# The first attention's queries: from a stage of their own to steps between its groups

## What was changed

`first_queries` goes. `attention0` gets the tokens and the query weights and makes the queries itself, for two batches (a pair, 112 rows) at a time, in every second batch's even unit, between its groups of the first step; the pair's moments, inverse root and normalisation stand in steps 1 to 3 of the even unit of the batch before. The inverse root is three Newton steps on VectorE (DVE) from a guess by integer operations, where before ScalarE (ACT) had a square root. The scaling of the transposed rows goes from DVE to ACT. Each pair's parts are stored with 12 transfers of 112 tokens a row, where a chunk's 12 had 448. At the start the rows and query weights are loaded first, then the key and value weights, then the contexts. A function `attention`, which nothing called, is deleted as well.

```diff
@@ -793,6 +157,10 @@
         weights = [(w_sb[:, :, 0, :], wk.rearrange("(k p) n -> p k n", p=128)),
                    (w_sb[:, :, 1, :], wv.rearrange("(k p) n -> p k n", p=128)),
-                   (bk_sb[:], bk[:]), (ident[:], ident_d[:])]
+                   (bk_sb[:], bk[:])]
+        query_weights = [(ident[:], ident_d[:]), (lw[:], ln_w[:]), (lb[:], ln_b[:]), (bq_sb[:], bq[:]),
+                         (wq_sb[:], wq.rearrange("(k p) n -> p k n", p=128))]
+
+        def pairs_at(i, b, ahead):
+            p, odd = divmod(PB * i + b + ahead, 2)
+            return (p,) if odd == 0 and 0 <= p < PAIRS else ()
+
+        def store_queries(eng, p, units):
+            eng.wait_ge(s_qs, p + 1)
+            for u in units:
+                for r in range(6):
+                    eng.dma_start(q_rows[u, r, :, :, p * S:(p + 1) * S],
+                                  q_parts[p % 2][:, Q_PART[r], u, :]).then_inc(s_qst[p % 2], 16)
...
@@ -836,18 +219,31 @@
                              bias_row[(w // 2) % 2][:].unsqueeze(1).to_broadcast([1, HU, LK])).then_inc(s_stack[s], 16)
                 for r in range(6):
                     sp.dma_start(stack_k[s][r:96:6, :, 0:LK], k_parts[u][:, K_PART[r], :]).then_inc(s_stack[s], 16)
+                sp.wait_ge(s_qst[(n // 2) % 2], STORED * (n // 4 + 1))
                 sp.dma_start(stack_q[s][0:96, :, :],
                              q_stack[u, :, :, bass.ds(n * LQ, LQ)]).then_inc(s_stack[s], 16)
 
-            load_ctx(0, 0)
+            def load_x(p):
+                sp.dma_start(x_in[p % 2][0:S], x_d[p * S:(p + 1) * S, :]).then_inc(s_x[p % 2], 16)
+
+            load_x(0)
+            for dst, src in query_weights:
+                sp.dma_start(dst, src).then_inc(s_qw, 16)
             for dst, src in weights:
                 sp.dma_start(dst, src).then_inc(s_weights, 16)
+            load_ctx(0, 0)
+            load_x(1)
             load_ctx(1, 1)
             sp.wait_ge(s_init, MEMSETS)
             sp.wait_ge(s_ones, 64)
 
             def body(i):
                 for b in range(PB):
+                    for p in pairs_at(i, b, 3):
+                        store_queries(sp, p, range(1 if p == 0 else 2))
+                        if p + 2 < PAIRS:
+                            sp.wait_ge(s_xn, p + 1)
+                            load_x(p + 2)
                     if batch_in(i, b + 3) and not (isinstance(i, int) and PB * i + b + 3 < 2):
...
+            def scale_columns(p):
+                act.wait_ge(s_qw, 16 * len(query_weights))
+                act.wait_ge(s_xp, p + 1)
+                for kt in range(KT):
+                    nc.scalar.activation(x_t[:, kt, :], pj[:, kt * S:(kt + 1) * S], ACT.Identity,
+                                         bias=lb[:, kt:kt + 1], scale=lw[:, kt:kt + 1]).then_inc(s_xt, 1)
...
@@ -923,6 +326,11 @@
                 for v in range(UPI):
                     b, u = v // 2, v % 2
                     for ss in range(NSS):
+                        if u == 0 and ss == 0:
+                            for p in pairs_at(i, b, 3):
+                                scale_columns(p)
+                        if u == 0 and ss == 1 and pairs_at(i, b, 3) == (0,):
+                            store_queries(act, 0, range(1, 2))
...
@@ -951,14 +359,66 @@
+            def row_moments(p):
+                dve.wait_ge(s_x[p % 2], 16 * (p // 2 + 1))
+                step(nc.vector.bn_stats(stats[0:S], x_in[p % 2][0:S]))
+                dve.wait_ge(s_dv, steps[0])
+                step(nc.vector.bn_aggr(aggr[0:S], stats[0:S]))
+                dve.wait_ge(s_dv, steps[0])
+
+            def inverse_root():
+                step(nc.vector.tensor_scalar(scaled[0:S], aggr[0:S, 1:2], ly.eps, ROOT_SCALE, ALU.add, ALU.mult))
+                dve.wait_ge(s_dv, steps[0])
+                step(nc.vector.tensor_scalar(rstd[0:S].bitcast(I32), scaled[0:S].bitcast(I32), 1, None,
+                                             ALU.logical_shift_right))
+                dve.wait_ge(s_dv, steps[0])
+                step(nc.vector.tensor_scalar(rstd[0:S].bitcast(I32), rstd[0:S].bitcast(I32), -1, ROOT_GUESS, ALU.mult,
+                                             ALU.add))
+                dve.wait_ge(s_dv, steps[0])
+                for three in (3.0, 12.0, 768.0):
+                    step(nc.vector.tensor_scalar(square[0:S], rstd[0:S], rstd[0:S, 0:1], scaled[0:S, 0:1], ALU.mult,
+                                                 ALU.mult))
+                    dve.wait_ge(s_dv, steps[0])
+                    step(nc.vector.tensor_scalar(rstd[0:S], square[0:S], -three, rstd[0:S, 0:1], ALU.add, ALU.mult))
+                    dve.wait_ge(s_dv, steps[0])
+
+            def normalize_rows(p):
+                wait(dve, s_xp, p)
+                nc.vector.tensor_scalar(x_n[0:S], x_in[p % 2][0:S], aggr[0:S, 0:1], rstd[0:S, 0:1], ALU.subtract,
+                                        ALU.mult).then_inc(s_xn, 1)
+
+            def split_queries(p):
+                parts, src = q_parts[p % 2], pj[:, 0:KT * S].rearrange("p (k t) -> p k t", k=KT)
+                dve.wait_ge(s_qp, p + 1)
+                wait(dve, s_qst[p % 2], STORED * (p // 2))
+                for m in range(KT):
+                    nc.vector.tensor_scalar(q32[:, m, :], src[:, m, :], bq_sb[:, m:m + 1], ly.scale, ALU.add,
+                                            ALU.mult).then_inc(s_q32, 1)
+                    nc.vector.tensor_scalar(parts[:, 0, m, :], src[:, m, :], bq_sb[:, m:m + 1], ly.scale, ALU.add,
+                                            ALU.mult).then_inc(s_q32, 1)
+                dve.wait_ge(s_q32, 4 * (p + 1))
+                step(nc.vector.tensor_tensor(q_rest[:], q32[:], parts[:, 0], ALU.subtract))
+                step(nc.vector.tensor_tensor(parts[:, 1], q32[:], parts[:, 0], ALU.subtract))
+                dve.wait_ge(s_dv, steps[0])
+                nc.vector.tensor_tensor(parts[:, 2], q_rest[:], parts[:, 1], ALU.subtract).then_inc(s_qs, 1)
+
+            row_moments(0)
+            inverse_root()
+            normalize_rows(0)
+            dve.wait_ge(s_qw, 16 * len(query_weights))
             nc.vector.tensor_copy(identb[:], ident[:]).then_inc(s_identb, 1)
...
@@ -990,6 +450,16 @@
                             copy_keys(i, b, K_AT[ss, BEHIND_MAX])
                         if pair == 3 and unit_in(i, w):
                             split_max(i, w)
+                        if u == 0 and ss == 0:
+                            for p in pairs_at(i, b, 3):
+                                split_queries(p)
+                        for p in pairs_at(i, b, 4):
+                            if u == 0 and ss == 1 and p > 0:
+                                row_moments(p)
+                            if u == 0 and ss == 2 and p > 0:
+                                inverse_root()
+                            if u == 0 and ss == 3 and p > 0:
+                                normalize_rows(p)
                         for at in (BEHIND_EXP, BEHIND_PV):
                             if u == 1 and (ss, at) in K_AT and batch_in(i, b + 2):
                                 copy_keys(i, b, K_AT[ss, at])
@@ -1055,6 +525,8 @@
                 batch = PB * i + b + 1
                 if n == 0:
                     wait(pe, s_kd, 6 * (batch + 1))
+                    for p in pairs_at(i, b, 3):
+                        pe.wait_ge(s_q32, 4 * (p + 1))
                 else:
...
@@ -1069,6 +541,9 @@
                 batch = PB * i + b + 2
                 if n == 0:
                     wait(pe, s_vd, 6 * batch)
+                    if batch == 0:
+                        pe.wait_ge(s_weights, 16 * len(weights))
+                        pe.wait_ge(s_q32, 4)
...
+            def transpose_tokens(p):
+                wait(pe, s_kd, 6 * (2 * p - 1))
+                pe.wait_ge(s_xn, p + 1)
+                for kt in range(KT):
+                    mm = nc.tensor.transpose(pj[:, kt * S:(kt + 1) * S], x_n[0:S, kt * 128:(kt + 1) * 128], ident[0:S, 0:S])
+                mm.then_inc(s_xp, 1)
+
+            def project_queries(p):
+                pe.wait_ge(s_xt, 2 * (p + 1))
+                for m in range(KT):
+                    for kt in range(KT):
+                        mm = nc.tensor.matmul(pj[:, m * S:(m + 1) * S], wq_sb[:, kt, m * 128:(m + 1) * 128], x_t[:, kt, :],
+                                              start=(kt == 0), stop=(kt == KT - 1))
+                mm.then_inc(s_qp, 1)
...
@@ -1093,9 +583,14 @@
                         if unit_in(i, w):
                             max_scores(i, w, pair)
                         project(i, v, (ss, BEHIND_MAX))
+                        queries = pairs_at(i, v // 2, 3) if v % 2 == 0 and ss == 0 else ()
+                        for p in queries:
+                            transpose_tokens(p)
                         if unit_in(i, v):
                             for j in range(3):
                                 exp_scores(i, v, 3 * ss + j)
```

(149 more changed lines are left out.)

650 lines of the change are left out of this document (removed).

## The computation

```python
x = layer_norm(hidden_states, ln1_w, ln1_b)
q = (x @ q_w + q_b).reshape(B, LQ, H, HD).transpose(0, 2, 1, 3)
k = (encoder_hidden_states @ k_w + k_b).reshape(B, LK, H, HD).transpose(0, 2, 1, 3)
v = (encoder_hidden_states @ v_w + v_b).reshape(B, LK, H, HD).transpose(0, 2, 1, 3)
scores = jnp.einsum('bhqd,bhkd->bhqk', q, k) * scale
scores = jnp.where(mask, scores, mask_value)
out = jnp.einsum('bhqk,bhkd->bhqd', jax.nn.softmax(scores, axis=-1), v)
...
```

## The kernel as it stood

| | us |
|---|---|
| median of 3 runs (lowest to highest) | 3291.38 (3288.92 to 3295.18) |
| the profiled execution, its own time | 3297.73 |
| the profiled execution, its span | 3295.9 |

### Profiler output for the unedited kernel

The page is one execution under the profiler, slowest core; times in us unless marked ns, Lnnn a source line. Parts: engine busy times, 40 slices in busy tenths (PEclk is TensorE's granted clock), DMA queues, the critical chain, the costliest instruction groups (busy, mean ns, idle before and its releaser), DMA issues.

```text
span 3295.9 us, 105884 instructions
## 1 busy us (share of the span) xinstructions
PE 3046.0 (92%) x43840; PEld 1912.1 (58%) x43840; DVE 2078.6 (63%) x5324; ACT 1532.5 (46%) x3511; POOL 1518.6 (46%) x1442
## 2 busy tenths in 40 slices
PE   2799999999999999945999999999999999999998
PEld 1466666666666666633566666666666666666555
DVE  5344444444444444423777887788778877888786
ACT  0133333333333333321555555556555655555555
POOL 0555555555555555505344453445354535453540
PEclk7999999999999999976999999999999999999999
DMA  5777777777777676651333343433333333333331
GB/s 132 155 164 166 165 161 164 162 163 166 165 165 164 153 163 160 145 136 48 99 84 101 96 112 85 112 89 109 88 109 95 103 95 105 92 102 95 100 76 35
DMA packets 304438, 402.33 MB, mean 122 GB/s; under 512 B 187884, under 2 KB 207212, under 8 KB 303960
## 3 DMA queue, kind: packets, MB, share of 16 engines
q1 hardware_dynamic: 278736, 384.83, 47.7%
q10 hardware_dynamic: 25224, 10.74, 1.6%
HBM read 150.05 MB, written 16.52 MB: 51 GB/s over the span
## 4 chain that ended last, share of the span: by engine, by line
PE 38%; DVE 12%; SPq 3%; issue 1%; ACTq 1%; DMA 1%; ACT 0%; POOL 0%; DVEq 0%
DVE a_mx L1580 8%; PE a_pv L1791 8%; PE a_ex L1766 7%; PE a_mx L1750 6%; PE a_ex L1769 6%; PE a_pj L1803 4%; PE a_pj L1833 3%; PE a_pj L1840 2%; SPq L1298 2%; PE a_pj L1821 1%; DVE a_pair_max L1580 1%; SPq L1283 1%; DVE a_act_t L1638 1%; PE a_ex L1778 1%; DVE a_act_t L1644 1%
## 5 line engine op out<-in xcount | busy, mean ns | idle before, releaser
L1580 DVE CUSTOM_DVE_ANT_0 a_mx<-a_mx,a_mask_f 128x500 f32<-128x500 f32 x1536 | 1000.3, 708 | 317.6 <-PE a_mx L1750 315.7
L1467 ACT ACTIVATE a_probs<-a_ex 128x448 f32<-128x448 f32 x1536 | 724.2, 545 | 491.5 <-PE a_ex L1769 489.9
L987 DVE TENSOR_REDUCE a_neg_max<-a_mx 128x1 f32<-128x1500 f32 x256 | 440.5, 1721 | 505.7 <-PE a_mx L1012 505.7
L1769 PE MATMUL a_ex<-a_stack_q,a_stack_k 112*128 112x224 bf16 (+1 forms) x3072 | 550.9, 260 | 0.0
L935 ACT ACTIVATE a_probs<-a_ex 128x448 f32<-128x448 f32 x768 | 363.3, 549 | 399.0 <-PE a_ex L1024 399.0
L1766 PE MATMUL a_ex<-a_i,a_stack_m 120*128 120x448 bf16 x1536 | 547.3, 356 | 0.0
L1365 POOL TENSOR_SCALAR a_mask_f<-a_mask_f 128x1500 f32<-128x1500 f32 x32 | 127.5, 3986 | 706.7 <-DMA a_mask_f<-in_amask 706.6
L1078 PE MATMUL a_pj<-a_ctxt,a_w_sb 128*128 128x512 f32 (+1 forms) x768 | 375.5, 612 | 44.8 <-DVE a_identb L956 38.1
L1064 PE MATMUL a_pj<-a_w_sb,a_ctxt 128*128 128x256 f32 (+1 forms) x1536 | 384.9, 393 | 5.9 <-ACT a_v_sb L919 2.7
L1769 PEld LDWEIGHTS a_ex<-a_stack_q,a_stack_k 112*128 112x128 bf16 (+1 forms) x3072 | 301.7, 98 | 144.1 <-issue 0.7
L1750 PE MATMUL a_mx<-a_stack_k,a_stack_q 48*128 48x500 bf16 x1536 | 342.9, 380 | 38.9 <-DVE a_pair_max L1580 35.4
(11 more groups left out here) (132 smaller groups left out, 3837.1 us busy)
## 6 DMA issues: line engine op xcount, KB each, us to landing
a_stack_k<-a_k_parts SPq DMA_DIRECT2D x384, 375.0 KB
a_ctxt<-in_ctx_t SPq DMA_DIRECT2D x64, 1500.0 KB, 6.6
a_stack_k<-a_mask_p SPq DMA_DIRECT2D x256, 164.1 KB
a_stack_k<-a_k_parts SPq DMA_DIRECT2D x1536, 23.4 KB
a_mask_f<-in_amask SPq DMA_DIRECT2D x64, 328.1 KB
a_kmask<-in_kmask SPq DMA_DIRECT2D x32, 187.5 KB, 7.6
a_stack_q<-q_stack SPq DMA_DIRECT2D x64, 84.0 KB
q_stack<-a_q_parts SPq DMA_DIRECT2D x192, 28.0 KB, 1.9
```

The costliest lines, as they stand in the source:

```text
L987: nc.vector.tensor_reduce(neg_max[w % 2][:, pair:pair + 1], mx[:, :, 0:CH], AX.XY, ALU.max, negate=True).then_inc(s_mxd, 1)
L1467: nc.scalar.activation(probs[t % NP][:], ex[slot % 3][:, 0:COLS], ACT.Exp).then_inc(s_exp, 1)
L1580: nc.vector.tensor_tensor_reduce(out=mx[j][:, 0:CH], in0=mx[j][:, 0:CH], in1=mask_f[x][:, c * CH:(c + 1) * CH], scale=1.0, scalar=-3.40282 ...
L1769: mm = nc.tensor.matmul(dst[:, g * 4 * LQ:(g + 1) * 4 * LQ], stack_k[s][0:ROWS_EXP[g], g, keys], stack_q[s][0:ROWS_EXP[g], 4 * g:4 * g + 4 ...
```

## A guess before measuring

The prediction took PE to limit attention0 (288.4 us busy of 300). It summed 3291.4 - 61.5 (start) + 3 (pipeline) + 29 (pairs) + 1 (stores) = 3263 us and predicted 3262 us, range 3244 to 3280.

## On the chip

| us | before | after |
|---|---|---|
| median | 3293.28 (4 runs, 3288.92 to 3299.49) | 3270.58 (4 runs, 3267.29 to 3276.05) |
| profiled execution's span | 3295.9 | 3274.3 |

What follows compares the result with a forecast made beforehand.

Steps and rivals of the forecast that it cites:

- the gain at the start: Start of attention0: first key projection about 61.5 us earlier, less some 3 us for pairs 0 and 1 in the pipeline.
- the term of the loop: Inside attention0's loop: PE's query work adds about 29 us for 15 pairs, at 1.9 us a pair.
- The start of the keys: Start of attention0: first key projection at 25 to 28 us instead of 87.98, the first pair's queries ready before the context.
- The cost of the pipeline at the start: Start of attention0: pairs 0 and 1 pass from engine to engine with nothing else to do, some 3 us lost.
- The cost of a pair on TensorE: PE in attention0: two transposes of 0.2 us, eight passes bound by 0.19 us weight loads; 1.9 us a pair.
- 29 us for the pairs: Loop of attention0: PE's time for the 15 pairs made inside, at 1.9 us each, adds about 29 us.
- The short stores: Query stores in attention0: four times the rows at a quarter length, queues 72% busy, a batch of slack; 1 us.
- The way to a slower kernel: Pairs stop PE at bank pj, short stores delay stack loads: over 4 us more a pair, about 3325 us; slower 0.03.
- VectorE and ScalarE work hides: Inside attention0: the queries' VectorE and ScalarE work, some 5 us for 80 us of attention, hides behind PE.

## Afterwards

### Why the prediction was right in the whole, and where steps missed

The forecast was 3262 us with a range of 3244 to 3280; measured were 3270.6. The main cause of the outcome is that the separate stage ahead of the first attention is gone: its first key projection starts at 27.24 us for 87.98. With the query work of all but the first two pairs and its stores left out of the loop as well, the kernel took 3247.6 us for 3293.5 before, 45.9 us less (with the stores kept, 3238.5 us, 54.9 less). Making the queries inside the loop takes part of this back: 30 batches took 1245.3 us before, 1275.3 and 1267.1 us in two executions of the kernel after, and 1245.4 with the queries not made. So the gain was forecast at 28.5 us and measured at 22.7 by the medians. The direction and the rough size were right; the gain at the start was put too high (61.5 less 3 us, where the profiles show 51.0 at the first reduction of the second batch), and the term of the loop came out by luck.

- **The start of the keys** was put at 25 to 28 us, from the delay between the first load and the first key projection of before. It came at 27.24 us. The number was right, but not the reason that the first pair's queries would be ready before the context. The query weights took 17.6 us to land, the pair's transposes began only at 21.17 us, and the last wait of the first key projection was for the split of the queries, at 27.1 us, with the context there at 22.9 and its mask at 26.7.
- **The cost of the pipeline at the start**, 3 us, was mis-sized. From the first key projection to the first score for a maximum it cost 8.1 us, and at the first reduction of the second batch 60.7 had become 51.0 us. The second pair's steps stand between the keys and the values (the second key projection waited 2.40 us for VectorE, 0.93 before), and the low clock reaches further into this work: 0.83 over that stretch for 0.87.
- **The cost of a pair on TensorE** was put at 1.9 us, with each of the eight passes of the projection bound by its weight load of 0.19 us, and counted for 15 pairs. This is the step that failed. In the timeline the eight passes of one pair took 1.15 us in the loop, 0.14 us each, though each weight load is still recorded with 0.19 us; an undisturbed batch with a pair is 1.17 us longer than one without (41.66 for 40.49 us), and 14 pairs are made in the 30 batches. So the term was 16.4 us and not 29. The loads overlap one another and the products. The Trainium skill (TensorE: Matmul & The Clock Gate, section Architectural detail) says that a product can begin before its weight load is complete; the trace agrees: in such a pair each product's record begins before the end of its load's.
- **29 us for the pairs** came out close all the same, by luck: a second cost that the sum left out made up for the first. The stretch grew by 30.0 us in the profiled execution, 13.6 more than the pairs. TensorE's gaps are 8.3 us longer in all (30.2 us for 21.9), and three more places at half clock are an estimated 5.1 us. The same program in another execution grew by 21.8 us, 5.4 more than the pairs, with 3.5 us of gaps and one place more than before. So the extra is 5 to 14 us and differs from one execution to the next.
- **The short stores** were taken for 1 us. Leaving them out changed nothing: 3272.1 us for 3270.6, and with no query work the 30 batches took 1245.6 us without them and 1245.4 with them. The Trainium skill (DMA: Bandwidth & Descriptors, Specifications) wants 512 bytes or more for full rate, and these rows have 112 x 2 = 224 bytes; the runs show that it doesn't matter here, with a batch of slack.
- **The way to a slower kernel**, a stop at the bank `pj` of over 4 us a pair, didn't come. A pair waited 0.3 us there for ScalarE.
- **VectorE and ScalarE work hides**, as forecast: TensorE's waits for the two don't grow in sum. For ScalarE it helps that the root left it. With the square root on ScalarE again the kernel took 3277.8 us, 7 us more with intervals that overlap, and in its trace TensorE waited 15.9 us for exponentials behind two table loads of 1.28 us a pair.

What stays open is why some of these places have a gap and most have none, and so how much of the 5 to 14 us belongs to the query work. The gaps stand multiples of 256 of TensorE's instructions apart, at each of them TensorE goes on 1.2 to 2.0 us after a 16 KiB packet of the queue for instructions has landed, and nearly all come while the transfer engines are full. That fits a wait for instructions; a run that moves the places is missing.

### What to carry to other kernels

A stage that the rest waits for costs its whole length, its barrier and the loads behind it; the same work between the groups of a loop that TensorE limits costs TensorE's own time and little else, if every hand-over has a step of slack. Price that time by the difference of two undisturbed iterations, not by adding the lengths of records that overlap, and add something for what an already full loop does irregularly, here 5 to 14 us in 1250. Run the same program twice before a difference of this size is explained. Before work goes on ScalarE between exponentials, look whether it brings table loads with it. And count the instructions of a variant that adds some: if the count hasn't changed, the variant is the old kernel.

### What the runs showed of the hardware

- TensorE's gaps for which the profile names no wait stand at multiples of 256 of its recorded instructions, in all seven traces, and not every such place has one. The stretch of 30 batches after has 167 such places and 24 gaps of over 0.35 us. At 23 of them the transfer engines had been busy for over 0.9 of the 4 us ahead, but 66 places passed without such a gap under the same load. At each gap TensorE goes on 1.2 to 2.0 us after a 16 KiB packet of the queue `q8 instruction` landed.
- Behind a gap of 2.7 us the granted clock was 0.50 for the next 3 us in one execution, and 1.00 behind the same gap in another execution of the same program.
- A split step on VectorE, a subtraction of 128x224 fp32 to bf16, took 0.38 us at the start, where GpSimd was idle, and 1.27 us at each of its 14 places in the loop, where GpSimd was busy throughout. In the kernel after:

```profile
28.51 0.38 DVE L407 TENSOR_TENSOR a_q_parts<-a_q,a_q_parts 128x224 bf16<-128x224 f32 x1
...
1240.22 1.27 DVE L407 TENSOR_TENSOR a_q_parts<-a_q,a_q_parts 128x224 bf16<-128x224 f32 x1
```
